# A decoder of two layers: expert weights split ahead of the base weight, and unit-matrix products in eight places of TensorE's order

## The diff under test

In ITEMS the two expert weights come ahead of the base weight, and their split steps move from behind the base weight to the time of the first batch's output projection. A new step, fill, writes a given number of products of the 128 by 128 unit matrix (float32) with itself into one bank of ringA. Nothing reads them. It stands in eight places, with 25, 6, 12, 7, 22, 5, 7 and 14 products.

```diff
-         ("wbase", 4, 512, 0), ("wexp", 4, E0 * R0 + E0, 3), ("wexpb", 1, 512, 4), ("wq1", 4, 512, 1),
+         ("wexp", 4, E0 * R0 + E0, 3), ("wexpb", 1, 512, 4), ("wbase", 4, 512, 0), ("wq1", 4, 512, 1),
...
-... ("ctxq", 0), ("q0", 1, 1), ("smax0", 0, 0, 4),
+... ("ctxq", 0), ("q0", 1, 1), ("fill", 25), ("smax0", 0, 0, 4),
...
-... ("ctxq", 1), ("att0", 1, None, 0, 2), ("corr", 0), ("corr", 1), ("last0", 0), ("att0", 1, None, 2, 4), ("out0", 0), ("norm", 1, 0), ("att0", 1, None, 4, 5), ("turn", 1, 0),
+... ("ctxq", 1), ("fill", 6), ("att0", 1, None, 0, 2), ("corr", 0), ("corr", 1), ("last0", 0), ("w", "wexp"), ("att0", 1, None, 2, 4), ("out0", 0), ("w", "wexpb"), ("norm", 1, 0), ("att0", 1, None, 4, 5), ("fill", 12), ("turn", 1, 0),
             ("quant", 0), ("norm", 2, 0), ("att0", 1, None, 5, 7), ("turn", 2, 0), ("w", "wbase"), ("att0", 1, None, 7, 9),
-            ("w", "wexp"), ("w", "wexpb"), ("last0", 1), ("ffn0g", 0), ... ("norm", 1, 1), ("turn", 1, 1),
-            ("ffn0b", 0), ("quant", 1), ("norm", 2, 1), ("turn", 2, 1), ("norm", 3, 0), ("ffn0g", 1), ...
+            ("last0", 1), ("ffn0g", 0), ... ("norm", 1, 1), ("fill", 7), ("turn", 1, 1),
+            ("ffn0b", 0), ("quant", 1), ("norm", 2, 1), ("fill", 22), ("turn", 2, 1), ("norm", 3, 0), ("fill", 5), ("ffn0g", 1), ...
...
     if old:
         SCHEDULE += [("out4", *old, 0)]
+    if n == 0:
+        SCHEDULE += [("fill", 7)]
     if new and n < len(UNITS4) - 1:
         SCHEDULE += [("mrow4", *new)]
...
-... ("mix1", 0), ("dn", 0),
+... ("mix1", 0), ("dn", 0), ("fill", 14),
              ("out4", *now, 0), ("out4", *now, 1), ...
...
+                if what == "fill":
+                    count, = k
+                    t = bank(pe, ringA, "fill")
+                    for _ in range(count):
+                        pe.matmul(t[:, 0:P], ident[:, :], ident[:, :], start=True, stop=True)
```

More of the change, by code:

```diff
@@ L65 @@
 SCHEDULE = [("norm", 0, 0), ("w", "wq0"), ("turn", 0, 0), ("norm", 0, 1), ("w", "wkv0"),
[1 row of a table removed]
[1 row of a table added]
             ("smax0", 0, 8, 16), ("kv0", 1), ("smax0", 0, 4, 8), ("w", "wo0"), ("smax0", 0, 16, 24), ("mrow0", 0),
[1 row of a table removed]
[1 row of a table added]
             ("quant", 0), ("norm", 2, 0), ("att0", 1, None, 5, 7), ("turn", 2, 0), ("w", "wbase"), ("att0", 1, None, 7, 9),
[2 rows of a table removed]
+            ("last0", 1), ("ffn0g", 0), ("w", "wq1"), ("out0", 1), ("ffn0y", 0), ("norm", 1, 1), ("fill", 7), ("turn", 1, 1),
+            ("ffn0b", 0), ("quant", 1), ("norm", 2, 1), ("fill", 22), ("turn", 2, 1), ("norm", 3, 0), ("fill", 5), ("ffn0g", 1), ("turn", 3, 0), ("w", "wv1"), ("ffn0y", 1), ("ffn0b", 1),
             ("p1", 0, 0, 0), ("p1", 0, 0, 1), ("norm", 3, 1), ("w", "wk1"), ("p1", 0, 2, 0), ("p1", 0, 2, 1), ("turn", 3, 1), ("v1t", 0), ("p1", 0, 1, 0), ("p1", 0, 1, 1),
@@ L154 @@
         SCHEDULE += [("norm", 5, 0)]
-SCHEDULE += [("ffn1a", 0, 0), ("ffn1a", 0, 1), ("nrm4", *now, 1), ("low4", *now, 1), ("pack4", *now)] + [("wlow", "worg", j) for j in range(4)] + [("w", "worg"), ("mix1", 0), ("dn", 0),
+SCHEDULE += [("ffn1a", 0, 0), ("ffn1a", 0, 1), ("nrm4", *now, 1), ("low4", *now, 1), ("pack4", *now)] + [("wlow", "worg", j) for j in range(4)] + [("w", "worg"), ("mix1", 0), ("dn", 0), ("fill", 14),
              ("out4", *now, 0), ("out4", *now, 1), ("norm", 5, 1), ("scale", 5, 1), ("ffn1b", 0, 0), ("turn", 5, 1), ("tlow", 5, 1, 0), ("tlow", 5, 1, 1), ("ffn1b", 0, 1),
@@ L477, in _ @@
                 what, *k = step
-                if what == "turn":
+                if what == "fill":
[3 more added lines that the diff above has]
+                        pe.matmul(t[:, 0:P], ident[:, :], ident[:, :], start=True, stop=True)
+                elif what == "turn":
                     s, b = k
```

## The program it belongs to

```python
# x: (2, 256, 512); ctx: (2, 512, 512)
x = x + attn0(layernorm(x))                 # 32 query heads of 16, one key and value head, causal
q1, q2 = fake_quant(layernorm(x)), fake_quant(ctx)
x = x + matmul(q1, q2)                      # quantised product
h = layernorm(x)
combine = top2_normalised(softmax(h @ W_router.T))
x = x + h @ W_base.T + b_base + 2 * sum_e(combine_e * (h @ A_e.T) @ B_e.T)
x = x + attn1(layernorm(x))                 # attention over heads within one token
x = x + xattn1(layernorm(x), ctx)           # 16 query heads of 96, 4 key and value heads
x = x + ffn1(layernorm(x))                  # base weight and 8 mixed low-rank experts
```

## Baseline

| what | value |
|---|---|
| median of 3 runs | 637.76 us (633.9 to 638.66) |
| profiled execution, its own time | 634.02 us |
| its span | 632.2 us |
| TensorE matmul busy | 556.9 us (88%) |
| TensorE weight load busy | 449.9 us (71%) |
| VectorE busy | 394.0 us (62%) |
| ScalarE busy | 243.2 us (38%) |
| GpSimd busy | 111.8 us (18%) |
| mean granted TensorE clock | 0.916 |

### Its profile

One profiled execution on the slowest core, in us unless ns is written; L12 is line 12 of the kernel. 1 busy time (PEld: TensorE's weight loads), 2 busy tenths in 40 slices (PEclk: granted clock), 3 DMA queues, 4 the chain that ended last, 5 costly groups with the idle time before them and its releaser, 6 DMA issues.

```text
span 632.2 us, 12249 instructions
## 1 busy us (share of the span) xinstructions
PE 556.9 (88%) x5085; PEld 449.9 (71%) x5088; DVE 394.0 (62%) x746; ACT 243.2 (38%) x450; POOL 111.8 (18%) x128
## 2 busy tenths in 40 slices
PE   3869998976949999798888899999999999999798
PEld 3858854634828778688786777878777878768586
DVE  5375556575576837375364576685959597986542
ACT  3101134444132212113131375474847485765100
POOL 3203000006103165204024230011420030000000
PEclk9956589889786999896999799999999999999799
DMA  6688000201510213201002211002220022121000
GB/s 205 173 228 173 5 1 4 85 1 27 190 51 1 67 51 120 71 13 54 23 18 76 62 40 49 27 27 79 76 85 26 26 92 93 39 80 32 19 34 33
DMA packets 19237, 40.38 MB, mean 64 GB/s; under 512 B 4128, under 2 KB 10432, under 8 KB 18928
## 3 DMA queue, kind: packets, MB, share of 16 engines
q0 software_dynamic: 5760, 22.10, 10.6%
q1 hardware_dynamic: 11504, 13.84, 8.0%
q10 hardware_dynamic: 1920, 3.67, 2.4%
HBM read 31.81 MB, written 3.18 MB: 55 GB/s over the span
## 4 chain that ended last, share of the span: by engine, by line
PE 66%; DVE 13%; DMA 7%; issue 6%; ACT 6%; POOL 2%; SPq 0%; ACTq 0%; DVEq 0%; POOLq 0%
PE psA L408 11%; PE psA L409 10%; PE psA L410 10%; PE psA L428 3%; DVE small L1037 2%; DVE PTR L1044 2%; PE psB L468 2%; PE psA L443 2%; PE psA L722 2%; PE psB L453 2%; PE psB L456 2%; PE psB L454 2%; PE psA L723 2%; PE psA L724 2%; PE psA L425 2%
## 5 line engine op out<-in xcount | busy, mean ns | idle before, releaser
L1044 DVE TENSOR_TENSOR PTR<-PTS,PTR 128x512 fp32r<-128x512 f32 x96 | 69.2, 721 | 13.7 <-ACT PTS L969 13.0
L1037 DVE TENSOR_REDUCE small<-psA 128x1 f32<-128x384 f32 x128 | 66.1, 542 | 5.5 <-PE psA L443 5.1
L968 ACT ACTIVATE PTR<-psA 128x512 fp32r<-128x512 f32 x96 | 57.5, 599 | 27.9 <-PE psA L724 27.1
L408 PE MATMUL psA<-HH,WH 128*128 128x256 f32 (+1 forms) x176 | 54.1, 307 | 3.7 <-DVE HL L1044 3.7
L969 ACT ACTIVATE PTS<-psA 128x512 f32<-128x512 f32 x96 | 57.2, 596 | 0.0
L409 PE MATMUL psA<-HL,WH 128*128 128x256 f32 (+1 forms) x176 | 53.0, 301 | 0.0
L410 PE MATMUL psA<-HH,WL 128*128 128x256 f32 (+1 forms) x176 | 53.0, 301 | 0.0
L1044 DVE TENSOR_TENSOR STK<-psA,STK 128x512 fp32r<-128x512 f32 (+1 forms) x28 | 15.5, 558 | 53.0 <-ACT STK L950 30.2
L1473 POOL TENSOR_TENSOR WL<-stage,WH 128x384 fp32r<-128x384 f32 (+1 forms) x18 | 22.8, 1270 | 129.8 <-ACT WH L849 129.8
L1015 DVE TENSOR_REDUCE EARLY<-psA 128x2 f32<-128x512 f32 (+1 forms) x48 | 32.0, 689 | 18.9 <-PE psA L428 18.9
L1479 POOL TENSOR_TENSOR WL<-stage,WH 128x512 fp32r<-128x512 f32 (+1 forms) x29 | 35.6, 1255 | 44.2 <-ACT WH L832 44.2
(11 more groups left out here) (293 smaller groups left out, 1396.7 us busy)
## 6 DMA issues: line engine op xcount, KB each, us to landing
stage<-in_wxq POOLq DMA_DIRECT2D x4, 768.0 KB, 5.1
stage<-in_wxo POOLq DMA_DIRECT2D x4, 768.0 KB, 5.1
H<-scratch SPq DMA_DIRECT2D x12, 192.0 KB, 2.7
stage<-in_ctxn POOLq DMA_DIRECT2D x2, 1024.0 KB, 7.3
STK<-scratch ACTq DMA_DIRECT2D x4, 512.0 KB, 7.9
STK<-scratch SPq DMA_DIRECT2D x4, 512.0 KB, 9.7
stage<-in_ctxt POOLq DMA_DIRECT2D x2, 1024.0 KB, 5.6
STK<-STK SPq DMA_DIRECT2D x30, 64.0 KB, 2.0
```

Source lines behind the costliest of these rows:

```text
L408: pe.matmul(o, sh, mh, start=first, stop=False)
L968: act.activation(high4(s), place[("t4", kv, b, s)][:, :], ACT.Exp, scale=SX_SCALE).then_inc(*ev("h4", kv, b, s))
L1037: dve.tensor_reduce(small[:, n:n + 1], place[("s4", kv, b, n)][:, 0:384], AX, ALU.max).then_inc(*ev("m4", kv, b, n))
L1044: dve.tensor_tensor(out=o, in0=t, in1=plain(high), op=ALU.subtract).then_inc(*ev(*key))
```

## Timing with the edit

The kernel now needs 4.4% less time.

The changed kernel took 608.18 us (median of 4 runs, 605.07 to 613.01) against 637.92 us, the median of four runs of the kernel before, a ratio of 0.9556 with a 95% interval of 0.951 to 0.9601. The prediction was 618 us with a range of 607 to 629. The profiled execution was the slowest of the four, 613.01 us, and its span is 21.0 us shorter than the span before.

The account below looks back on a forecast made before the run. TensorE was taken to bound the kernel, often at half clock or waiting for a norm or transfer. Gains of 4 + 2 + 2 + 0.5 + 4 + 7.5 = 20 us of 637.76 gave 618 us, 8 in 10 between 607 and 629.

Parts of the forecast that it names:

- a wait costs twice: Behind TensorE's long waits: clock granted 0.50 while busy, eight turns 1.97 us against 1.09 at full clock.
- 13.2 us of waits ahead of two turns: Gaps said to take added products: eight in all, with 13.2 us ahead of two turns among the scores.
- the fills don't outlast their waits: In the eight gaps: 25 products in 6.9 us leave 0.27 us each, the upper estimate per product; little added to the path.
- The two stretches behind the late waits and the one at 184 us: Half of each slow stretch given back: about 4 us at 184 to 200 us, about 2 each near 350 and 590.
- the quantised product: Products added ahead of the quantised product give back about 0.5 us.
- The moved weights, 7.5 us: 4.7 us wait at 150.6 us removed, ScalarE's copy at 156.69 about 3 us earlier, full clock behind: together about 7.5 us.
- The first scores, "4 of at most 14": Stretch from 37 to 84 us, called uncertain: VectorE's reductions, second batch's transfers and a clock fall near 50 us limit the gain.
- the other terms: All but the first scores: 4 us at 184 to 200, 2 near 350, 2 near 590, 0.5 quantised product, 7.5 moved weights.

Follow-up runs that it names:

- the second trace of the change: The whole change run once more, unedited, beside the kernel before at 634.68 us, for another profiled execution: 608.58 us, ratio 0.951.

## Looking back

### Why the prediction was right, and where a term was mis-sized

**Main cause.** The added products keep TensorE's clock at its upper level over waits in which it would fall to 0.50, so that the real work behind runs at full rate. With the eight groups of products alone the kernel took 614.35 us instead of 636.18; with the moved weights alone 629.11; with both 608.18; and with the moved weights and one product in each place, which turns the banks but leaves TensorE idle, 627.2. The activity is thus worth some 19 to 22 us and the weights' order some 7. Times within the kernel are those of the trace before, where no other trace is named.

**That a wait costs twice, as itself and as half clock behind it: right.** Between 32 and 36 us of the trace before TensorE did nothing and the granted clock was 0.57, and then 0.50:

```profile
32.00:36.00 4.00, 0.00 (x0) 0.57 1.06 217
36.00:40.00 4.00, 3.16 (x14) 0.50 0.87 179
```

With 25 products in that wait the clock was 1.00 from 32 to 36 us. Behind the filled wait at 169 us of the trace after eight turns took 1.11 us, as against 1.97 before. The prediction also counted 13.2 us of waits ahead of two turns; 7.5 us of these lie at the start of the kernel, where no product was added, and only 5.7 us in a filled place. The Trainium skill, page "TensorE: Matmul & The Clock Gate", section "HAM oscillation — how this bites in real kernels", describes this alternation of matmuls and DMA waits with a clock that falls in the waits; the trace agrees, and shows 0.50 behind the 5.7 us wait on VectorE as well.

**That the fills don't outlast their waits: right for the largest, wrong for the 7 near 350 us.** 0.27 us each was the upper estimate, from turns of 0.14 us; 25 took 5.74 us, 0.23 each, in a wait of 6.9 us. But in both traces of the change the 7 products near 350 us ran at half clock and took 3.3 us. The VectorE result that the next product needs was there 1.1 us before that product could start. In the trace of the change:

```profile
331.43 3.27 PE L484 MATMUL psA<-ident 128*128 128x128 f32 x14
333.27 0.17 DVE L1047 TENSOR_REDUCE small<-small 128x8 f32<-128x16 f32 x1
334.54 0.27 PE L715 MATMUL psA<-ident,small 128*8 128x128 f32 x1
```

With the eight groups alone the same 7 ran at full clock and left 0.23 us of the wait:

```profile
335.33 1.83 PE L484 MATMUL psA<-ident 128*128 128x128 f32 x14
337.40 0.27 PE L715 MATMUL psA<-ident,small 128*8 128x128 f32 x1 [0.23 <-DVE small L1047]
```

**The two stretches behind the late waits and the one at 184 us: right in the main.** The forecast was 4 us at 184 to 200, 2 near 350 and 2 near 590. By the starts of the same VectorE instructions, both traces of the change gained 4.5 us from the norm at 188 us to 205 us (from 12.0 to 16.5 us ahead in the first), and 1.6 us near 590. Near 350, from 336 to 372 us, one gained 1.9 us and the other 0.4. Around the quantised product (0.5 forecast) both gained 1.2 to 1.6 us from 113 to 116 us, but so did the kernel with the moved weights alone, with 1.6; from 116 to 149 us one trace gained 0.3 us and the other lost as much. Not forecast were 2.2 us more between 205 and 263 us, in both traces of the change. They go with the clock, in a place without added products: the trace with the eight groups alone gained 3.5 us there at a clock of 1.00:

```profile
244.00:248.00 4.00, 4.00 (x140) 1.00 0.64 164
248.00:252.00 4.00, 4.00 (x145) 1.00 0.38 107
```

The trace without the first 25 products lost 0.9 us there, with half clock:

```profile
244.00:248.00 4.00, 2.57 (x25) 0.64 0.60 168
248.00:252.00 4.00, 4.00 (x135) 0.50 0.22 70
```

**The moved weights, 7.5 us: right.** Alone they were worth 7.1 us, and in each of the five traces with moved weights the stretch from 151 to 175 us gained 8.9 us. About 4.7 us of it is the wait itself. ScalarE's copy, which stood behind the last weight, started at 150.37 us in place of 156.69, which is 6.3 us earlier, 3.6 more than the 2.7 us gained until then. With the old order and 18 products in that wait, the work from the expert product to the base product took 14.2 us in place of 17.8: so 3.5 us hangs on the clock, which the moved weights keep up by leaving no wait.

**The first scores, "4 of at most 14": the term that was mis-sized.** The 25 products ahead of the first scores were to give back 4 us. The kernel with all of the change but these products took 620.28 us, 15.9 us less than before, and the other terms had been put at 16. The whole change took 608.18, so the first group is worth about 12 us, three times the forecast, and the point of 618 us came out 10 us too high. The time lies just inside the range of 607 to 629; two of the changed kernel's eight executions, 600.08 and 605.07 us, lie below it. The step that failed is the choice of 4: it took little to be gained until the clock fell again in the narrow products near 50 us, as VectorE's reductions would bind and the second batch's transfers would end only near 63 us.

The clock does fall there, in all four traces with the 25 products (two of the change, and two with the weights in the old order), and is 0.50 from 52 to 72 us. But in three of the four it stayed at 1.00 until about 48 us. Where it did, the scores ended earlier, the key and value products came sooner, and the kernel was 4.6 to 7.3 us ahead of the kernel before by 87 us; the traces of the three kernels with moved weights and one or no product in that place lay between 2.0 us behind and 1.5 us ahead. VectorE's reductions did bind, twelve of them back to back in 7.36 us in the second trace of the change, and yet that left this gain. The transfers did not: the product that starts at 62.42 us before started at 55.52 us there, with transfers running until 60 us and TensorE waiting for none of them. Between the trace without the group and the second trace of the whole change 9 us lie at 87 us, and 3 us more come from 205 to 263 us; whether that second part belongs to the first group, the traces don't settle.

**What stays open.** Why one execution lost the clock at 41 us. In that trace 1.9 us of idle time was left between the last added product and the scores, in the others 1.2, 0.2 and none; four traces don't settle whether that did it. The Trainium skill, same page, section "Part 1: The HAM clock gate (the "warmup" mystery)", says that the monitor runs freely and doesn't start with the kernel, so that the clock of the same kernel rises at a different instruction from run to run. Here it is the fall that came at different places, at 41 and 48 us behind the same products; that the free run of the monitor is the reason, no run here shows.

### What to carry to other kernels

A stretch of half clock behind a wait is a cost that the list of waits doesn't show: read the granted clock of the stretch behind each wait, and price the wait with the half-rate work that follows it. Products that nothing reads, in counts that mostly ended before their waits did, gave 22 us of 636 here, while moving work so that the wait is gone gave both the wait and the clock. A count sized at full clock can outlast its wait when the clock has fallen already: seven products took 3.3 us in place of 1.8. Price a clock effect from more than one trace: one execution showed 1 us for a group of products that was worth about 12.

### What was not expected of the hardware

With the 25 products the clock holds or falls at different places from run to run. The changed kernel's executions ran from 600.08 to 613.01 us, at mean clocks of 0.952 to 0.972, and those of the kernel before, timed beside them, from 633.52 to 639.32 us; how much of the wider spread comes from this one place no run shows. And TensorE was shown as busy for all of the time from 64 to 68 us, at a clock of 0.50, in the trace before and in both traces of the change: a full busy share in the profile is no sign that the clock will rise.
